# Two quads' values summed in one PSUM bank, a split first load, and new orders in a two-layer transformer kernel on eight cores

**Profiler page.** How to read it: one execution, slowest core, us unless ns; L and a number is a source line. 1 busy time by engine, 2 the same in 40 slices (tenths; PEclk the granted TensorE clock), 3 DMA queues, 4 the chain that set the end, 5 groups by cost and what they waited for, 6 DMA issues and landing times.

```text
span 143.5 us, 3335 instructions; the slowest of 8 cores (142.7 to 143.5 us)
## 1 busy us (share of the span) xinstructions
PE 137.8 (96%) x1254; PEld 108.6 (76%) x1254; DVE 95.2 (66%) x257; ACT 88.2 (61%) x180; POOL 33.5 (23%) x40
## 2 busy tenths in 40 slices
PE   7999999999899999999999999999999999998994
PEld 2488555565469999999999999999766856555872
DVE  6668999887654087554372462768789799864861
ACT  3058948887696867635337546344754977898340
POOL 8410900062238946008010010000052000010100
DMA  4899999810000000000000006000000000000011
GB/s 112 143 288 329 295 230 289 295 39 0 0 7 0 0 0 5 0 0 5 0 0 2 5 0 219 0 7 0 0 0 5 0 0 5 0 0 5 0 37 37
DMA packets 4350, 8.45 MB, mean 59 GB/s; under 512 B 368, under 2 KB 2672, under 8 KB 4336
## 3 DMA queue, kind: packets, MB, share of 16 engines
q1 hardware_dynamic: 4336, 8.25, 19.9%
HBM read 6.41 MB, written 0.26 MB: 47 GB/s over the span
## 4 chain that ended last, share of the span: by engine, by line
PE 89%; DVE 5%; ACT 3%; issue 1%; DVEq 0%; ACTq 0%
PE pair L646 20%; PE pair L618 11%; PE pair L606 7%; PE pair L630 6%; PE pair L596 5%; PE pair L631 5%; PE pair L634 5%; PE pair L583 4%; DVE top L970 3%; PE pair L703 3%; PE pair L710 3%; PE pair L672 3%; PE pair L685 2%; ACT probs L762 2%; PE pair L738 2%; PE pair L694 2%
## 5 line engine op out<-in xcount | busy, mean ns | idle before, releaser
L762 ACT ACTIVATE hidden<-pair,second 128x256 f32<-128x256 f32 x64 | 28.6, 476 | 22.1 <-PE pair L634 16.5
L970 DVE TENSOR_REDUCE top<-pair 128x4 f32<-128x1024 f32 x32 | 38.2, 1220 | 5.0 <-PE pair L583 4.6
L762 ACT ACTIVATE probs<-pair 128x1024 f32<-128x1024 f32 x32 | 31.8, 1025 | 7.4 <-PE pair L596 7.2
L646 PE MATMUL pair<-w,hidden 128*128 128x128 f32 x256 | 34.9, 276 | 0.0
L646 PEld LDWEIGHTS pair<-w,hidden 128*128 128x128 f32 x256 | 31.7, 191 | 0.4
L630 PE MATMUL pair<-xM_hi,w_hi 128*128 128x256 f32 x64 | 21.8, 341 | 0.0
L634 PE MATMUL pair<-xM_lo,w_hi 128*128 128x256 f32 x64 | 18.0, 282 | 0.0
L631 PE MATMUL pair<-xM_hi,w_lo 128*128 128x256 f32 x64 | 18.0, 282 | 0.0
L618 PE MATMUL pair<-probs,val 128*32 128x256 f32 x256 | 16.8, 384 | 0.8 <-ACT probs L762 0.5
L984 DVE SCALAR_TENSOR_TENSOR x<-pair,gates,x 128x128 f32<-128x128 f32 x32 | 9.7, 346 | 10.9 <-PE pair L646 10.2
L606 PE MATMUL pair<-warm 128*128 128x512 bf16 x42 | 15.5, 461 | 1.0 <-DVE warm L1150 1.0
(11 more groups left out here) (118 smaller groups left out, 187.9 us busy)
## 6 DMA issues: line engine op xcount, KB each, us to landing
w<-in_w SPq DMA_DIRECT2D x8, 512.0 KB, 7.9
pack<-qk_parts SPq DMA_DIRECT2D x6, 256.0 KB, 2.8
third<-in_third SPq DMA_DIRECT2D x1, 898.0 KB, 10.8
wgu<-in_wgu SPq DMA_DIRECT2D x1, 384.0 KB, 9.8
first<-in_first SPq DMA_DIRECT2D x1, 256.5 KB, 4.6
x<-in_x SPq DMA_DIRECT2D x2, 128.0 KB, 3.4
out<-x SPq DMA_DIRECT2D x2, 128.0 KB, 1.9
wd<-in_wd SPq DMA_DIRECT2D x1, 192.0 KB, 10.2
```

The lines of the kernel that those rows point to most:

```text
L646: last = mm(banks[WORK_BANKS["result", b, e][0]][:, tile * P:(tile + 1) * P], hidden[:, (NCH * b + c) % RING, tile * P:(tile + 1) * P], w2 ...
L762: return nc.scalar.activation(dst, src, func, **kw)
L970: v.tensor_reduce(top[b][:, g, :, columns_of].rearrange("p c j -> p j c"), pair_banks("score", l, b, g, p), AX, ALU.max).then_inc(S["max_d ...
```

**Old kernel.**

| what | value |
|---|---|
| time before, median of 3 | 145.42 us (145.21 to 145.44) |
| the profiled execution's own time | 145.29 us |
| its span, slowest core (7) | 143.5 us (cores: 142.7 to 143.5) |
| granted TensorE clock | 1.0 on all cores |
| PE busy | 137.8 us, 96% |
| DVE busy | 95.2 us, 66% |
| ACT busy | 88.2 us, 61% |
| POOL busy | 33.5 us, 23% |
| share of the chain that ended last | PE 89%, DVE 5%, ACT 3%, issue 1% |
| warm multiplications on PE (L606) | 42 of them, 15.5 us busy |

**Computes.**

```python
x = x + attn0(layernorm(x))     # 16 heads of width 8, T = 256, D = 128, B = 16
x = x + moe(layernorm(x))       # 8 experts of 512 hidden, relu, gates by entmax(1.5)
x = x + attn1(layernorm(x))     # 16 heads of width 8, with bias and rotary embedding
x = x + ffn(layernorm(x))       # silu(gate) * up, hidden 384, integer weights
# in both attentions, per head:
attn  = softmax(scale * Q @ K.T)
heads = attn @ V                # width 8
out   = heads.reshape(...) @ W_out
```

**Patch.** One bank and one copy for two quads, other loads, other tables.

- The values of quads 2x and 2x+1 now go to one bank. The second quad's matmuls take the 32 columns of the value tile that begin 9 earlier, so that its 9 rows stand behind those of the first, and they accumulate on the first quad's. The value tile is widened to 32 columns per head, with zeros between.
- There are two copies by ACT instead of four per batch and layer, and two transpositions per half of the tokens instead of four. DVE's reciprocal and product read the same numbers in another layout, and the rows of both output weights are put in the new order.
- Batch 0's tokens come in two halves, one from SP's queue and one from ACT's. The `first` load (256.5 KB before) now holds only the identity and a column; the projections' weights are a load of their own (192 KB) in ACT's queue. Batch 1's tokens wait for `first`, and the large weights for the projections' weights.
- The output tile shares memory with `x1`. All tables of slots and banks are new. There are as many warm multiplications as before (42).

```diff
 SCORES_AT = {
-    (0, 0): [397, 401, 532, 571, 623, 641, 684, 784],
+    (0, 0): [390, 395, 525, 560, 616, 664, 687, 777],
...
-    (1, 1): [4435, 4488, 4511, 4577, 4612, 4679, 4787, 4861],
+    (1, 1): [4377, 4438, 4452, 4519, 4557, 4615, 4729, 4803],
...
 VALUES_AT = {
-    (0, 0): [727, 893, 1024, 1122],
-    (0, 1): [1279, 1369, 1513, 1603],
-    (1, 0): [4096, 4309, 4529, 4634],
-    (1, 1): [4805, 5008, 5040, 5077],
+    (0, 0): [720, 893, 1029, 1126],
+    (0, 1): [1309, 1446, 1466, 1540],
+    (1, 0): [4031, 4231, 4470, 4575],
+    (1, 1): [4764, 4952, 4987, 5024],
 }
...
 HEADS_AT = {
-    (0, 0): [772, 939, 1081, 1166],
-    (0, 1): [1324, 1414, 1602, 1648],
-    (1, 0): [4141, 4368, 4573, 4679],
-    (1, 1): [4871, 5071, 5087, 5122],
+    (0, 0): [938, 1171],
+    (0, 1): [1570, 1588],
+    (1, 0): [4285, 4620],
+    (1, 1): [5017, 5068],
 }
...
-        val = each("val", [P, TC * H * VH + VW - VH])
+        val = each("val", [P, VH + TC * H * VW])
...
-        heads_T = each("heads_T", [P, HG, T])
+        heads_T = each("heads_T", [P, VPAIRS, T])
...
-            load_tokens(0)
+            sp.dma_start(x0[0][:, 0:P], t["x"][0, 0:P, :]).then_inc(S["x0_half_loaded"][0], 16)
             load(first[:, :], t["first"], S["first_loaded"])
+            sp.wait_ge(S["first_loaded"], 16)
             load_tokens(1)
-            sp.wait_ge(S["x0_loaded"][0], 16)
+            sp.wait_ge(S["proj_loaded"], 16)
             load_weight(w1, "w1")
...
-                name = f"V{l}{g}"
+                x, s = divmod(g, VQ)
+                name = f"V{l}{x}"
                 pe.wait_ge(S["exp_done"], pair_count(l, b, g, PAIRS - 1))
...
-                wait_bank("single", name, b)
+                if s == 0:
+                    wait_bank("single", name, b)
                 for c in range(TC):
                     for j in range(HJ):
-                        h = HJ * g + j
-                        last = mm(banks[bank_of(name, b)][32 * j:32 * j + VW, 0:T], val[b][:, (c * H + h) * VH:(c * H + h) * VH + VW],
-                                  probs[:, quad_number(l, b, g) % PROBQ * HJ + j, c, :], start=(c == 0), stop=(c == TC - 1))
+                        at = (c * H + HJ * g + j) * VW + VH * (1 - s)
+                        last = mm(banks[bank_of(name, b)][32 * j:32 * j + VW, 0:T], val[b][:, at:at + VW],
+                                  probs[:, quad_number(l, b, g) % PROBQ * HJ + j, c, :], start=(s == c == 0), stop=(s == VQ - 1 and c == TC - 1))
...
-                    for g in (HG - 2, HG - 1):
-                        pe.wait_ge(freed(f"V{l}{g}", b), freed_count(f"V{l}{g}", b))
-                    for g in range(HG):
-                        last = tr(o[:, g * P:(g + 1) * P], heads_T[b][:, g, c * P:(c + 1) * P], ident)
+                    for x in range(VPAIRS):
+                        pe.wait_ge(freed(f"V{l}{x}", b), freed_count(f"V{l}{x}", b))
+                        last = tr(o[:, x * P:(x + 1) * P], heads_T[b][:, x, c * P:(c + 1) * P], ident)
...
-            def heads_out(l, b, g):
-                act.wait_ge(S["values_ready"], quad_number(l, b, g) + 1)
-                f(heads_T[b][:, g, :], banks[bank_of(f"V{l}{g}", b)][:, 0:T]).then_inc(freed(f"V{l}{g}", b), 1)
+            def heads_out(l, b, x):
+                act.wait_ge(S["values_ready"], quad_number(l, b, VQ * x + VQ - 1) + 1)
+                f(heads_T[b][:, x, :], banks[bank_of(f"V{l}{x}", b)][:, 0:T]).then_inc(freed(f"V{l}{x}", b), 1)
...
+            act.dma_start(x0[0][:, P:2 * P], t["x"][0, P:2 * P, :]).then_inc(S["x0_half_loaded"][1], 16)
+            act.dma_start(proj[:, :], t["proj"]).then_inc(S["proj_loaded"], 16)
...
-FIRST_AT, FIRST_COLS = columns({"wqk0": 2 * P, "ident": P, "wv0": P, "key_col": 1})
+FIRST_AT, FIRST_COLS = columns({"ident": P, "key_col": 1})
+PROJ_AT, PROJ_COLS = columns({"wqk0": 2 * P, "wv0": P})
```

More of the change, by code:

```diff
@@ L54 @@
 VW = 32
+VQ = 2
+VPAIRS = HG // VQ
 RING = 6
@@ L97 @@
 VALUES_AT = {
-    (0, 0): [727, 893, 1024, 1122],
-    (0, 1): [1279, 1369, 1513, 1603],
-    (1, 0): [4096, 4309, 4529, 4634],
-    (1, 1): [4805, 5008, 5040, 5077],
+    (0, 0): [720, 893, 1029, 1126],
+    (0, 1): [1309, 1446, 1466, 1540],
+    (1, 0): [4031, 4231, 4470, 4575],
+    (1, 1): [4764, 4952, 4987, 5024],
 }
 VALUE_BANKS = {
[L105 to L108, removed]
+    (0, 0): [6, 6],
+    (0, 1): [0, 1],
+    (1, 0): [4, 6],
@@ L109 @@
+    (1, 1): [6, 3],
 }
 HIDDEN_AT = {
[4 rows of a table removed]
[4 rows of a table added]
 }
 HIDDEN_BANKS = {
-    (0,): [5, 4, 3, 6, 5, 3, 1, 7, 5, 3, 6, 5, 0, 1, 5, 0, 5, 6, 0, 5, 6, 3, 7, 3, 2, 5, 2, 3, 0, 1, 3, 7],
-    (1,): [5, 1, 3, 5, 1, 7, 6, 2, 0, 7, 4, 0, 7, 4, 4, 0, 7, 2, 6, 4, 5, 7, 6, 3, 5, 4, 5, 1, 6, 6, 7, 6],
+    (0,): [5, 7, 1, 5, 4, 3, 3, 4, 1, 5, 0, 5, 4, 5, 1, 2, 3, 5, 6, 7, 2, 6, 2, 0, 7, 6, 4, 7, 6, 3, 2, 4],
+    (1,): [4, 5, 6, 1, 0, 5, 3, 0, 1, 7, 2, 6, 1, 0, 6, 5, 2, 2, 3, 7, 6, 0, 4, 3, 2, 7, 5, 7, 7, 5, 7, 0],
 }
 RESULTS_AT = {
[4 rows of a table removed]
[4 rows of a table added]
@@ L128 @@
 }
 RESULT_BANKS = {
-    (0,): [2, 7, 4, 1, 1, 6, 4, 0],
-    (1,): [4, 3, 5, 0, 2, 3, 1, 0],
-}
-SINGLE_AT = {('P0xa', 0): 232, ('P0xb', 0): 242, ('P0k', 0): 264, ('P0q', 0): 286, ('P0v', 0): 308, ('k00', 0): 343,
[14 rows of a table removed]
-SINGLE_BANKS = {('P0xa', 0): 7, ('P0xb', 0): 1, ('P0k', 0): 6, ('P0q', 0): 7, ('P0v', 0): 3, ('k00', 0): 1, ('q00', 0): 0,
[12 rows of a table removed]
+    (0,): [2, 7, 6, 0, 5, 1, 6, 7],
+    (1,): [2, 3, 4, 1, 1, 6, 4, 2],
+}
+SINGLE_AT = {('P0xa', 0): 195, ('P0xb', 0): 225, ('P0k', 0): 260, ('P0q', 0): 282, ('P0v', 0): 304, ('k01', 0): 331,
[14 rows of a table added]
@@ L228 @@
-STATS_AT = {('0', 0, 0): 147, ('0', 0, 1): 155, ('0', 1, 0): 268, ('0', 1, 1): 284, ('M', 0, 0): 1405, ('M', 0, 1): 1413,
-    ('M', 1, 0): 2043, ('M', 1, 1): 2079, ('1', 0, 0): 2843, ('1', 0, 1): 2854, ('1', 1, 0): 4047, ('1', 1, 1): 4055,
-    ('F', 0, 0): 4985, ('F', 0, 1): 4993, ('F', 1, 0): 5262, ('F', 1, 1): 5282}
-APPLY_AT = {
-    ('0', 0): [217, 227],
-    ('0', 1): [351, 382],
-    ('M', 0): [1474, 1484],
-    ('M', 1): [2240, 2290],
-    ('1', 0): [2916, 2929],
-    ('1', 1): [4126, 4136],
-    ('F', 0): [5055, 5065],
-    ('F', 1): [5344, 5354],
+    (0,): [2047, 2102, 2127, 2221, 2580, 2622, 2669, 2795],
@@ new lines @@
+    (1,): [2976, 3213, 3309, 3387, 3647, 3807, 3899, 3969],
+}
+SCALAR_AT = {('P0xa', 0): 217, ('P0xb', 0): 260, ('P0k', 0): 296, ('P0q', 0): 313, ('P0v', 0): 340, ('k01', 0): 354,
[10 rows of a table added]
+VECTOR_AT = {('places', 0, 0): 143, ('places', 0, 1): 151, ('places', 0, 2): 159, ('places', 0, 3): 190, ('places', 0, 4): 208,
[3 rows of a table added]
+    ('J0a', 0, 0): 1396, ('m03', 1, 0): 1405, ('Mxb', 0, 0): 1555, ('Mxb', 0, 1): 1563, ('Mxa', 0, 0): 1594, ('Mxa', 0, 1): 1602,
+    ('O0b', 1, 0): 1629, ('O0a', 1, 0): 1728, ('R', 0, 0): 1735, ('O0a', 1, 1): 1757, ('shift', 0, 0): 1765, ('O0b', 1, 1): 1772,
+    ('J0a', 1, 0): 1881, ('J0b', 1, 0): 2007, ('Mxb', 1, 0): 2375, ('Mxa', 1, 0): 2383, ('Mxb', 1, 1): 2391, ('Mxa', 1, 1): 2399,
+    ('R', 1, 0): 2523, ('B2', 0, 0): 2549, ('shift', 1, 0): 2576, ('P1q', 0, 0): 3098, ('P1q', 0, 1): 3114, ('P1v', 0, 0): 3147,
+    ('P1k', 0, 0): 3181, ('P1k', 0, 1): 3197, ('rope_k', 0, 0): 3234, ('rope_low', 0, 0): 3282, ('rope_low', 0, 1): 3296,
+    ('B2', 1, 0): 3629, ('m10', 0, 0): 3667, ('m11', 0, 0): 3920, ('m12', 0, 0): 4100, ('P1q', 1, 0): 4184, ('P1q', 1, 1): 4199,
+    ('P1k', 1, 0): 4218, ('P1k', 1, 1): 4234, ('rope_k', 1, 0): 4254, ('rope_low', 1, 0): 4270, ('rope_low', 1, 1): 4290,
[5 rows of a table added]
@@ new lines @@
+STATS_AT = {('0', 0, 0): 110, ('0', 0, 1): 118, ('0', 1, 0): 246, ('0', 1, 1): 254, ('M', 0, 0): 1418, ('M', 0, 1): 1426,
+    ('M', 1, 0): 2068, ('M', 1, 1): 2076, ('1', 0, 0): 2858, ('1', 0, 1): 2866, ('1', 1, 0): 3990, ('1', 1, 1): 3998,
+    ('F', 0, 0): 4929, ('F', 0, 1): 4937, ('F', 1, 0): 5216, ('F', 1, 1): 5224}
+APPLY_AT = {
+    ('0', 0): [179, 197],
+    ('0', 1): [343, 354],
+    ('M', 0): [1488, 1498],
+    ('M', 1): [2164, 2174],
+    ('1', 0): [2928, 2949],
+    ('1', 1): [4070, 4080],
+    ('F', 0): [4998, 5008],
+    ('F', 1): [5285, 5296],
@@ L254 @@
-SYNC_AT = {('pack1', 0): 3372, ('store', 0): 5394, ('store', 1): 5559}
-WARM_AT = [35, 39, 56, 74, 91, 108, 126, 143, 160, 177, 195, 203, 212, 220, 238, 251, 255, 304, 593, 601, 659, 818, 822, 831, 969,
-    1409, 1452, 4013, 4053, 4136, 4165, 4270, 4358, 4471, 4943, 5291, 5374, 5460, 5527, 5531, 5540, 5548]
-WARM_BANKS = [1, 7, 2, 3, 0, 6, 1, 5, 6, 6, 7, 2, 1, 7, 4, 3, 5, 0, 0, 1, 6, 7, 7, 7, 1, 1, 7, 1, 1, 3, 3, 1, 7, 4, 1, 7, 6, 1, 4,
+    (0,): [1743, 1746, 1753, 1769, 1780, 1790, 1798, 1806, 1815, 1823, 1963, 1971, 1979, 1987, 1995, 2003, 2015, 2023, 2031],
@@ new lines @@
+    (1,): [2562, 2565, 2572, 2601, 2609, 2619, 2643, 2651, 2659, 2690, 2830, 2838, 2846, 2855, 2892, 2900, 2938, 2946, 2959],
+}
```

(52 more changed lines are left out.)

14 lines of the change are left out of this document (1 added, 13 removed), and 157 rows, old and new, of tables (EXPS_AT, EXP_BANKS, HIDDEN_AT, MAXIMA_AT).

**Effect.** The kernel now needs 0.83% more time.

| what | before | after |
|---|---|---|
| time, median (range) of 9 runs each | 145.28 us (145.19 to 145.5) | 146.5 us (145.68 to 147.53) |
| ratio, 95% interval | 1 | 1.0083, 1.0067 to 1.0099 |
| the profiled execution's own time | 145.29 us | 146.11 us |
| span of the slowest core | 143.5 us (core 7) | 144.3 us (core 2) |
| spans of the cores | 142.7 to 143.5 us | 141.7 to 144.3 us |

The kernel became slower, by 1.2 us in the median. Two things besides: its times scatter by 1.85 us where those of before scatter by 0.31, and its cores no longer agree, as their spans in the profiled execution show.

What follows compares the result with a forecast made beforehand. PE was taken as the bound (busy 96% of the span, 89% of the chain); -1.4 transpositions, -0.1 copies, -0.2 start, +0.1 waits sum to -1.6 us, shaded to -1.5: 143.9 us, range 143.2 to 144.9.

Steps and rivals of the forecast that it cites:

- The sum of warm multiplications is kept: PE's warm multiplications: their sum stays as it was, so no term of the forecast was given to them.
- The first transposition, at 6.77 us behind the identity, comes about 1 us earlier.: Start of the kernel: with tokens and identity loaded apart, the first transposition on PE can come about 1 us earlier.
- The score matmuls win 0.2 us at the start.: Start: projections wait for their own 192 KB load, so score matmuls win only 0.2 us.
- My sentence for the other side: Late projections' weights in ACT's queue, and PE waiting for quad pairs and banks, give about 146.2 us; slower: chance 0.07.
- The transpositions that leave are worth 1.4 us, the copies 0.1, waits for banks cost 0.1.: Heads: 16 fewer transpositions save 1.4 us (at most 2.1), eight copies off ACT perhaps 0.1; bank and copy waits cost 0.1.
- The range and the chances: Whole kernel: 143.2 to 144.9 us; chances 0.88 faster by over 0.2%, 0.05 within 0.2%, 0.07 slower by over 0.2%.

**Why the prediction of 143.9 us was wrong.**

I expected 1.5 us less (143.9 us, range 143.2 to 144.9) and gave "faster" a chance of 0.88; it took 146.5 us, 1.2 us more than the 145.28 of before, ratio 1.0083 (1.0067 to 1.0099).

**The main cause: some cores reach their first score matmul late, because TensorE stands idle in the start and, on some of them, runs at half pace behind that.** Before, the eight cores get there at 9.95 to 10.83 us, after at 9.60 to 12.14, and the slowest core sets the time. In the profiled execution the slowest core (144.3 us) was late by batch 1's tokens, the next two (144.2 and 144.1) by the half pace. With five more warm multiplications ahead of the first transposition, as many as had stood there before, and nothing else changed, the ratio fell from 1.0083 to 1.0041 (1.0024 to 1.0058); with the loads of the start put back as well it was 1.0001 (0.9981 to 1.0021). With the loads put back alone it stayed at 1.0089 (1.0068 to 1.011). So half of the loss goes with the five, and the new loads make the other half once these are there. With both put back the kernel is still not faster than before: its scores start at 10.56 to 11.84 us, later than before though at full pace, and a stall of 0.8 us behind the start, told below, takes most of what the rest would gain.

- *"The sum of warm multiplications is kept", and so nothing of them was counted.* This step failed, and with the new tables it makes half of the loss. The sum is kept (42), their places are not: 9 instead of 14 stand ahead of the first transposition, and 27 instead of 24 behind the first score matmul. PE then stands idle for 0.5 to 1.9 us where warm multiplications ran before, and on two of the eight traced cores it goes on at half pace behind that: two warm multiplications in 0.85 us for 0.43, eight projections in 1.52 us for 0.89. The counter-test is the kernel before with five of them taken out and nothing else. Seven of its ten executions took 145.94 to 146.25 us; in the one of these that was traced, a core at half pace took 144.1 us and the others 142.1 to 142.7. The three others took 144.47 to 144.96 us, under the 145.38 of the kernel before beside them, so on average a loss isn't shown (ratio 1.0013, 0.9983 to 1.0043).
- *"The first transposition, at 6.77 us behind the identity, comes about 1 us earlier."* It came at 6.32 us on the slowest core, 0.45 us earlier. The reading of before was wrong: there the identity had landed at 5.86 us, and it was the queue of warm multiplications ahead of it on PE, without a gap, that set the 6.77. With five of these taken out, and the old loads, it came at 5.28 to 5.85 us. And a load of a quarter of the bytes (64.5 KB for 256.5) isn't a quarter as long: 4.07 us from issue to landing against 4.6, with the projections' weights now loading beside it. The Trainium skill, "DMA: Bandwidth & Descriptors", "Anatomy of one DMA — SWDGE (gpsimd) path", gives a transfer on GpSimd's path a fixed part of about 2.0 us beside the one that follows the bytes; these loads are issued by SP and not by GpSimd, and here too most of the time doesn't follow the bytes. Behind the load DVE now casts the identity three times before it normalises batch 0. With the casts moved behind, and batch 1's tokens issued early, the first transposition started at 5.23 to 5.78 us and the ratio was 1.0036 (1.0007 to 1.0064) against 1.0098 for early tokens alone. So the step would have been right for another order of DVE, and even there it didn't make the kernel faster, as the next point shows.
- *"The score matmuls win 0.2 us at the start."* They lost 1.3 us on the slowest core. I looked for the projections' weights as the thing that could land late. What landed late was batch 1's tokens (issued at 5.28 us for 1.73, landed at 8.84), on which batch 0's scores depend only through DVE's order, and, further on, the packing transfers, which wait behind weights issued later (6.76 us on one core, before at most 3.9 there). With tokens and large weights both issued early no packing transfer took over 4.2 us. The new loads alone, on the kernel before, made 147.4 us, ratio 1.0165 (1.0112 to 1.0217): on its slowest core PE stood idle for 2.75 us until what hung on batch 1's tokens was there, and then ran at a granted clock of 0.50. My sentence for the other side named the right neighbourhood, loads that land later together with new orders, and a time (146.2 us) close to the one measured. That was luck in the number: its mechanism, late projections' weights and waits for quads and banks, is not what the traces show.
- *"The transpositions that leave are worth 1.4 us, the copies 0.1, waits for banks cost 0.1."* The direction held, the size isn't shown by itself. 16 transpositions and 8 copies did leave. From the first score matmul to the end the kernel gained 0.5 us (132.6 to 132.1), and 1.3 us (131.3) once a stall was taken away that hid the rest. But the new orders and three more warm multiplications (about 0.21 us each at full pace) are in the same stretch, and no run took the transpositions alone. I didn't see that stall: the new order puts a subtraction of POOL (1.28 us) beside a tiny `tensor_scalar` of DVE, which then takes 0.98 us instead of 0.27 and ends as POOL's does, and PE waits 0.8 us for the gating. The Trainium skill, "SBUF — State Buffer", "Who interferes with whom", has a rule for it (a shared pair of ports, held by whoever issued first); the trace agrees in that POOL began first and both ended together. With POOL's two entries exchanged, old loads and five more warm multiplications, the kernel took 144.81 us, ratio 0.9952 (0.9929 to 0.9975), and without the exchange 145.55: the new values and their orders are worth 0.5% even with five multiplications more.
- *The range and the chances.* I argued that work leaving PE's queue is worth what it takes, from PE's 89% of the chain. That says nothing of the first 11 us, where loads, DVE's order and TensorE's pace decide. All tables were new, and I priced only what the diff removed.

What stays open: why an idle time of 0.60 us leaves one core at half pace and one of 0.81 us doesn't (in the kernel after, 1.06 us leaves one and 1.88 us doesn't); and how the loss by the new loads (0.4%) divides between tokens, packing transfers and DVE's order, for which no single edit was run with the pace kept. The new tables cost the start something besides the pace: with old loads and five more warm multiplications the first scores come at 10.56 to 11.84 us, 4.2 to 4.8 us behind the first transposition, against 4.0 to 4.1 before. The trace shows both halves of batch 1's normalisation ahead of batch 0's key cast on DVE there, but no run moved them.

**What to carry to other kernels.**

Where TensorE fills its start with multiplications that nobody reads, they should last until the real work begins: count those ahead of the first real matmul after every change of a table, not their sum, and if a load comes earlier, check that its consumers on an in-order engine do too. An idle TensorE in the start can cost twice, by the wait and by the pace behind it. On eight cores cut each core's span at a landmark (here the first score matmul) and compare the slowest of each part; a gain in the steady part (0.5 us) is easily smaller than what one unlucky core loses in the start (1.3 us). When an order is rebuilt, look for tiny instructions whose mean has jumped (0.27 to 0.98 us): the table that put them beside another engine's long one can be changed by two entries.

**What the runs showed of the hardware that was not expected.**

- The pace of TensorE's matmuls behind the warm-up can be half on one core and full on its neighbour, with the same program. In the kernel before less five warm multiplications, one to three cores of eight took 144.1 to 144.5 us in seven executions of ten, and none in three; the one of them that was traced ran its projections at half pace and was 1.4 to 2.0 us longer than the others of its execution.
- The granted clock reads 1.00 at the start even where the matmuls run at half pace (14 warm multiplications of 512 columns in 5.93 us); it showed 0.50 in only some cases, as on one core of the kernel with the old loads and 9 warm multiplications from 8 us on.
- A `tensor_scalar` on 128x2 numbers takes 0.98 us on DVE while POOL subtracts one 128x512 tile from another, and ends with it, for an operation that takes 0.17 us where POOL's order is changed (0.27 us before).
- A packing transfer took 2.5 to 3.9 us on one core before (at most 5.8 on any), 6.8 on it after, and 7.6 on another with early tokens and later casts. With the tokens early in both, the longest on any core fell from 6.1 to 4.2 us when the large weights were issued at 2.8 to 3.4 us instead of 5.1 to 5.9.
